# Filling and draining of a 32-graph attention pipeline: evictions against weight splits, two vector transfers, another order in the last graph

**Trace summary.** How to read it: one execution, slowest core, us unless ns; L and a number is a source line. 1 busy time by engine, 2 the same in 40 slices (tenths; PEclk the granted TensorE clock), 3 DMA queues, 4 the chain that set the end, 5 groups by cost and what they waited for, 6 DMA issues and landing times.

```text
span 1828.5 us, 47674 instructions
## 1 busy us (share of the span) xinstructions
PE 1806.6 (99%) x13992; PEld 1717.0 (94%) x13992; DVE 1631.8 (89%) x5291; ACT 1314.6 (72%) x3734; POOL 572.0 (31%) x852
## 2 busy tenths in 40 slices
PE   8999999999999999999999999999999999999997
PEld 8999999999999999999999999999999999999986
DVE  6899899999899999899998999998999988998986
ACT  4387777787777777767777777877777777777776
POOL 2333232333232332322332323332323323223322
PEclk9999999999999999999999999999999999999999
DMA  5222332222332232322223322223322223222222
GB/s 213 70 79 85 107 112 75 94 83 83 112 110 70 84 100 83 112 98 80 75 91 104 112 76 93 83 83 112 111 70 84 99 83 112 98 80 81 71 93 93
DMA packets 146029, 171.64 MB, mean 94 GB/s; under 512 B 9408, under 2 KB 132288, under 8 KB 145856
## 3 DMA queue, kind: packets, MB, share of 16 engines
q1 hardware_dynamic: 145984, 171.09, 27.9%
HBM read 57.80 MB, written 12.58 MB: 38 GB/s over the span
## 4 chain that ended last, share of the span: by engine, by line
PE 94%; DVE 3%; issue 1%; ACT 1%; DMA 1%; DVEq 0%; POOL 0%; ACTq 0%
PE ps_bank L1006 65%; PE ps_bank L1143 9%; PE ps_bank L1095 7%; PE ps_bank L1165 5%; PE ps_bank L1128 5%; PE ps_bank L1053 2%; PE ps_bank L1102 1%; DMA weight_room<-in_w 0%; DVE neg_t L949 0%; ACT prob L753 0%; DVE g_lo L884 0%; DVE any_t L957 0%; DVE z L839 0%; PE ps_bank L1038 0%; PE ps_bank L1174 0%
## 5 line engine op out<-in xcount | busy, mean ns | idle before, releaser
L762 ACT ACTIVATE prob<-prob,inv_sum 128x256 f32<-128x256 f32 x746 | 334.4, 502 | 149.7 <-DVE inv_sum L970 149.6
L753 ACT ACTIVATE prob<-neg_t,neg_max 128x256 f32<-128x256 f32 x768 | 382.8, 502 | 65.0 <-DVE neg_max L949 33.4
L949 DVE CUSTOM_DVE_ANT_0 neg_t<-ps_bank,adj_c 128x256 f32<-128x256 f32 x768 | 292.2, 418 | 51.8 <-PE ps_bank L1128 40.4
L773 ACT ACTIVATE prob_t<-ps_bank 128x512 f32<-128x512 f32 x384 | 224.7, 595 | 94.2 <-PE ps_bank L1143 86.0
L957 DVE TENSOR_REDUCE any_t<-neg_t 128x2 f32<-128x512 f32 x384 | 258.8, 675 | 0.3 <-issue 0.2
L1143 PE MATMUL ps_bank<-ident,prob 128*128 128x128 f32 x1536 | 217.5, 273 | 4.1 <-POOL prob L673 2.6
L658 POOL TENSOR_TENSOR h_lin_lo<-h_lin,h_lin_hi 128x384 fp32r<-128x384 f32 x128 | 121.1, 947 | 261.3 <-ACT h_lin_hi L726 261.3
L1143 PEld LDWEIGHTS ps_bank<-ident,prob 128*128 128x128 f32 x1536 | 179.8, 141 | 12.7 <-issue 5.8
L713 ACT ACTIVATE g_hi<-ps_bank 128x512 fp32r<-128x512 f32 x192 | 114.2, 595 | 89.7 <-PE ps_bank L1006 89.7
L1006 PE MATMUL ps_bank<-hT_hi,w_hi_left 128*128 128x256 f32 x576 | 167.5, 291 | 1.9 <-DVE hT_lo L811 1.5
L1006 PE MATMUL ps_bank<-hT_hi,w_lo_right 128*128 128x256 f32 x576 | 161.0, 280 | 0.0
(11 more groups left out here) (137 smaller groups left out, 5775.4 us busy)
## 6 DMA issues: line engine op xcount, KB each, us to landing
qk_stack<-qk_parts SPq DMA_DIRECT2D x384, 256.0 KB, 2.6
x_in<-in_x SPq DMA_DIRECT2D x32, 384.0 KB, 3.1
x<-in_x SPq DMA_DIRECT2D x32, 384.0 KB, 3.1
out<-acc SPq DMA_DIRECT2D x31, 384.0 KB, 2.5
adj_n<-in_adj SPq DMA_DIRECT2D x32, 256.0 KB, 2.8
adj_tr<-in_adj_t SPq DMA_DIRECT2D x32, 256.0 KB, 2.7
adj_c<-in_adj SPq DMA_DIRECT2D x32, 256.0 KB, 2.7
weight_room<-in_w SPq DMA_DIRECT2D x4, 576.0 KB, 4.2
```

Of the source, the lines that this page charges most:

```text
L753: ins = act.activation(prob[:, k % PROB_BUFS, i, :], neg_t[:, k % 2, i, :], ACT.Exp, bias=neg_max[:, col:col + 1], scale=-1.0, accum_out=r ...
L762: ins = act.activation(prob[:, k % PROB_BUFS, i, :], prob[:, k % PROB_BUFS, i, :], ACT.Copy, scale=row_scale[:, col:col + 1])
L773: act.activation(prob_t[:, :, 2 * pr:2 * pr + 2, qb * P:(qb + 1) * P], banks[BANK[step]][:, :].rearrange("p (a b m) -> p a b m", a=NB, b=2 ...
L949: ins = dve.tensor_tensor_reduce(neg_t[:, k % 2, i, :], banks[BANK[step]][:, i * NODES:(i + 1) * NODES], adj_c[:, qb, :], -2.0, BIG, ALU.a ...
```

**Starting point.**

| what | value |
|---|---|
| median of 3 runs | 1828.28 us (1825.51 to 1832.54) |
| profiled execution, its own time | 1830.25 us |
| its span | 1828.5 us |
| TensorE (PE) busy | 1806.6 us, 99% |
| VectorE (DVE) busy | 1631.8 us, 89% |
| ScalarE (ACT) busy | 1314.6 us, 72% |
| GpSimd (POOL) busy | 572.0 us, 31% |
| PE in the first and last fortieth of the span | 8 tenths, 7 tenths |
| chain that ended last | PE 94%, DVE 3%, ACT 1%, DMA 1%, issue 1% |

**Computes.**

```python
h = relu(layernorm(x))
for l in range(2):                                  # graph network
    u_left, u_right = h @ (h @ W_left[l].T).T / sqrt(H), h @ (h @ W_right[l].T).T / sqrt(H)
    u = u_left * triu(adj) + u_right * triu(adj, k=1).T
    e = exp(u) * adj
    att = e / (sum(e, axis=2) + 1e-10)
    h = relu(layer_norm(att @ (h @ W_lin[l].T + b_lin[l]), ln_a[l], ln_b[l]))
x = x + h
h = relu(layernorm(x))                              # attention, bias = adj + adj
scores = q @ k.T / sqrt(H) + 2 * adj
any_ = any(scores != 0, axis=-1)
p = nan_to_num(softmax(where(any_, scores, -inf)))
out = x + (p @ (h @ Wv.T + bv)) @ Wo.T + bo
```

**Modification.** In the first graph, ScalarE and VectorE evict the second G tile ahead of splitting the fourth weight, and the third tile ahead of the fifth; VectorE does further weight splits, and the first statistics of the next graph, later than before. The vectors come in two transfers: the two biases b_lin where all eight vectors stood, the other six after the sixth weight; H waits for the first, X for the second. In the last graph VectorE does the any-test of tile 11 and its scaling factor ahead of the low parts of O 0 and O 1, GpSimd scales tile 11 too, TensorE does the transposes P 10 and P 11 ahead of the two first parts of Y, and four groups of filler matmuls are added.

```diff
 WARM_LAST = {
-    119: (4, 9), 125: (6, 5), 129: (3, 5),
+    119: (4, 9), 125: (6, 5), 129: (3, 5), 148: (4, 3), 162: (3, 3), 163: (3, 2), 164: (7, 3),
 }
 TENSOR_LAST = (
...
-    (1, "S", 10), (1, "S", 11), (1, "P", 6), (1, "P", 7), (1, "P", 8), (1, "O", 1), (1, "P", 9), (1, "Y", 0, 0),
-    (1, "P", 10), (1, "Y", 1, 0), (1, "P", 11), (1, "O", 2, 0), (1, "O", 2, 1), (1, "Y", 0, 1), (1, "Y", 1, 1),
+    (1, "S", 10), (1, "S", 11), (1, "P", 6), (1, "P", 7), (1, "P", 8), (1, "O", 1), (1, "P", 9), (1, "P", 10),
+    (1, "Y", 0, 0), (1, "P", 11), (1, "O", 2, 0), (1, "Y", 1, 0), (1, "O", 2, 1), (1, "Y", 0, 1), (1, "Y", 1, 1),
 )
 SCALAR_FIRST = (
-    (0, "W", 0), (0, "T", 0, 0), (0, "T", 0, 1), (0, "W", 1), (0, "W", 2), (0, "G", 0, 0), (0, "W", 3),
-    (0, "G", 0, 1), (0, "W", 4), (0, "G", 0, 2), (0, "W", 5), (0, "HH", 0, 0), (0, "HH", 0, 1), (0, "E", 0, 0),
+    (0, "W", 0), (0, "T", 0, 0), (0, "T", 0, 1), (0, "W", 1), (0, "W", 2), (0, "G", 0, 0), (0, "G", 0, 1),
+    (0, "W", 3), (0, "G", 0, 2), (0, "W", 4), (0, "HH", 0, 0), (0, "W", 5), (0, "HH", 0, 1), (0, "E", 0, 0),
...
-    (1, "EX", 10), (1, "P", 7), (1, "EX", 11), (1, "P", 8), (1, "O", 1), (1, "P", 9), (1, "SC", 11), (1, "P", 10),
-    (1, "P", 11), (1, "O", 2, 0), (1, "O", 2, 1),
+    (1, "EX", 10), (1, "P", 7), (1, "EX", 11), (1, "P", 8), (1, "O", 1), (1, "P", 9), (1, "P", 10), (1, "P", 11),
+    (1, "O", 2, 0), (1, "O", 2, 1),
 )
 VECTOR_FIRST = (
     (0, "LNXa"), (0, "LNXb"), (0, "W", 0), (0, "T", 0, 0), (0, "T", 0, 1), (0, "W", 1), (0, "W", 2), (0, "G", 0, 0),
-    (0, "W", 3), (0, "G", 0, 1), (0, "W", 4), (0, "G", 0, 2), (0, "H", 0, 0), (0, "W", 5), (0, "H", 0, 1),
-    (0, "U", 0, 0), (0, "U", 0, 1), (1, "LNXa"), (0, "X", 0, 0), (0, "X", 0, 1), (0, "N", 0, 0), (0, "N", 0, 1),
-    (0, "T", 1, 0), (0, "T", 1, 1), (0, "W", 6), (0, "W", 7), (0, "G", 1, 0), (0, "G", 1, 1), (1, "LNXb"),
-    (0, "G", 1, 2), (0, "W", 8), (0, "H", 1, 0), (0, "H", 1, 1), (0, "U", 1, 0), (0, "U", 1, 1), (1, "T", 0, 0),
+    (0, "G", 0, 1), (0, "W", 3), (0, "G", 0, 2), (0, "H", 0, 0), (0, "W", 4), (0, "H", 0, 1), (0, "U", 0, 0),
+    (0, "U", 0, 1), (0, "W", 5), (0, "X", 0, 0), (0, "X", 0, 1), (0, "N", 0, 0), (0, "N", 0, 1), (0, "T", 1, 0),
+    (0, "T", 1, 1), (1, "LNXa"), (0, "G", 1, 0), (0, "W", 6), (0, "G", 1, 1), (1, "LNXb"), (0, "G", 1, 2),
+    (0, "W", 7), (0, "W", 8), (0, "H", 1, 0), (0, "H", 1, 1), (0, "U", 1, 0), (0, "U", 1, 1), (1, "T", 0, 0),
...
-    (1, "RS", 8), (1, "S", 10), (1, "R", 9), (1, "A", 10), (1, "RS", 9), (1, "O", 0), (1, "S", 11), (1, "R", 10),
-    (1, "RS", 10), (1, "O", 1), (1, "A", 11), (1, "R", 11), (1, "RS", 11), (1, "O", 2, 0), (1, "O", 2, 1),
+    (1, "RS", 8), (1, "S", 10), (1, "R", 9), (1, "A", 10), (1, "RS", 9), (1, "S", 11), (1, "R", 10), (1, "RS", 10),
+    (1, "A", 11), (1, "R", 11), (1, "RS", 11), (1, "O", 0), (1, "O", 1), (1, "O", 2, 0), (1, "O", 2, 1),
     (1, "Y", 0, 1), (1, "Y", 1, 1),
 )
 GPSIMD_FIRST = (
     (0, "LNXp"), (0, "MASK"), (0, "HL", 0, 0), (0, "HL", 0, 1), (0, "E", 0, 0), (0, "E", 0, 1), (0, "EL", 0, 0),
-    (0, "EL", 0, 1), (0, "X", 0, 0), (1, "LNXp"), (0, "X", 0, 1), (0, "HL", 1, 0), (0, "E", 1, 0), (0, "HL", 1, 1),
+    (0, "EL", 0, 1), (0, "X", 0, 0), (0, "X", 0, 1), (1, "LNXp"), (0, "HL", 1, 0), (0, "E", 1, 0), (0, "HL", 1, 1),
...
-    (1, "ACC"),
+    (1, "SC", 11), (1, "ACC"),
 )
 SYNC_FIRST = (
-    (0, "ldx"), (0, "W", 0), (0, "W", 1), (0, "W", 2), (0, "ldan"), (0, "ldat"), (0, "VEC"), (0, "W", 3),
-    (0, "W", 4), (0, "W", 5), (1, "ldan"), (0, "ldres"), (1, "ldx"), (0, "W", 6), (0, "W", 7), (0, "ldac"),
-    (0, "W", 8), (0, "W", 9), (1, "ldat"), (2, "ldx"), (0, "stack", 0), (1, "ldres"), (0, "stack", 1),
+    (0, "ldx"), (0, "W", 0), (0, "W", 1), (0, "W", 2), (0, "ldan"), (0, "ldat"), (0, "VEC", 0), (0, "W", 3),
+    (0, "W", 4), (0, "W", 5), (0, "VEC", 1), (1, "ldan"), (0, "ldres"), (1, "ldx"), (0, "W", 6), (0, "W", 7),
+    (0, "ldac"), (0, "W", 8), (0, "W", 9), (1, "ldat"), (2, "ldx"), (0, "stack", 0), (1, "ldres"), (0, "stack", 1),
...
                 elif kind == "VEC":
-                    sp.dma_start(vecs[:, :, :].rearrange("p i h -> p (i h)"),
-                                 vec[0:1, :].to_broadcast([P, VECTORS * H])).then_inc(vec_loaded, 16)
+                    part, sem = ((slice(0, LAYERS), bias_loaded), (slice(LAYERS, VECTORS), vec_loaded))[step[1]]
+                    sp.dma_start(vecs[:, part, :].rearrange("p i h -> p (i h)"),
+                                 vec[0:1, part.start * H:part.stop * H].to_broadcast([P, (part.stop - part.start) * H]))\
+                        .then_inc(sem, 16)
...
                     if isinstance(g, int) and g == 0:
-                        dve.wait_ge(vec_loaded, 16)
+                        dve.wait_ge(bias_loaded, 16)
...
                 elif kind == "X":
+                    if isinstance(g, int) and g == 0:
+                        dve.wait_ge(vec_loaded, 16)
+                        dve.sem_inc(passed, 1)
                     gnn_norm_stats(g, *step[1:])
```

More of the change, by code:

```diff
@@ L416, in build @@
         banks = [ctx.enter_context(nc.psum_tensor(f"ps_bank{i}", [P, 512], F32)) for i in range(8)]
+        bias_loaded = ctx.enter_context(nc.semaphore("bias_loaded"))
         vec_loaded = ctx.enter_context(nc.semaphore("vec_loaded"))
```

**Outcome.** New time over old: 0.9979, so close to no change.

| | before | after |
|---|---|---|
| median, 12 runs each | 1828.64 us | 1825.20 us |
| lowest to highest | 1825.51 to 1832.99 us | 1824.84 to 1825.57 us |
| profiled execution, own time / span | 1830.25 / 1828.5 us | 1824.84 / 1823.1 us |
| mean granted clock of the profiled execution | 0.998 | 1.000 |

The ratio is 0.9979, 95% interval 0.9970 to 0.9988: 3.4 us less, inside half a per cent. What strikes more is the scatter: 7.5 us before, 0.7 us after.

A forecast was written before the change was run, and what follows sets the result against it. TensorE was taken to bound the kernel almost everywhere, with gains only in filling and draining: 4.6 + 1.0 + 0.7 = 6.3 us, lowered to 5.8 us for later VectorE work, giving 1822.5 us; range 1818.5 to 1828.0 us.

The forecast's parts named there:

- Step 1: Filling, first graph: third G eviction over before H ends, so TensorE's 2.8 us wait ahead of U goes.
- Step 2: Filling, behind that wait: U's 18 matmuls leave the low clock, 4.94 us less 2 x 1.57, 1.8 us gained.
- Step 3: Draining: three new fillers ahead of the fifth score tile, near slow Y matmuls, transposes and scores; 1 us gained.
- Step 4: Draining: tenth transpose (0.43 us) moves into a wait ahead of Y, last eviction's wait (0.61 us) gets covered; about 0.7 us.
- Step 5: VectorE's any-test, residual statistics and weight parts come later and lose something: 5.8 us expected instead of the summed 6.3 us.
- The way to a slower kernel: Layer two: a VectorE weight part set back holds TensorE, second low-clock stretch; gain spent, 1.8 us twice, 1832 us.

**Why the prediction was right in its range and too large in its size.**

**The main cause.** Two things make the gain, both at the ends of the kernel. One wait of TensorE is gone: it stood for 2.3 to 2.8 us ahead of the first graph's U product, until a tile of G, one of U's factors, had been evicted behind a weight whose transfer came late. And TensorE no longer falls from 2.4 to 1.2 GHz beside its waits, which it did in some executions and not in others. The clock was tried by itself: with filler matmuls put into the old kernel's waits and nothing else moved, it took 1827.39 us beside 1830.18 us, 2.8 us less, at a mean clock of 1.000 in 10 of 11 runs; the old kernel reached that in none of 54. The moved bytes were tried by themselves too: with six of the eight vectors loaded behind the sixth weight instead of ahead of the fourth, and nothing else changed, the kernel took 1826.12 us beside 1829.87 us, 3.75 us less; there the wait and the low clock behind it go together.

Which of the two is the larger part of the measured 3.4 us is not settled. From the old kernel with its waits filled, 1827.39 us, to the full change's 1825.20 us in another job are 2.2 us, for the wait and the last graph's new order together. With the 2.8 us this makes 5.0 us and not 3.4, because the old kernel took 1830.18 us in the one job and 1828.64 us in the other. Taken from 1828.64 us, only 1.2 us would be the clock's, an estimate across jobs.

**The scatter of the kernel before was the clue.** In its 54 runs beside the experiments the time follows the mean granted clock:

| mean clock | runs | median us |
|---|---|---|
| 0.999 | 18 | 1828.5 |
| 0.998 | 23 | 1830.4 |
| 0.997 | 8 | 1831.5 |
| 0.996 | 3 | 1831.9 |
| 0.995, 0.994 | 1 each | 1833.0, 1835.5 |

A line through all of them has 1.34 us for each 0.001 and meets 1.000 at 1827.3 us, close to what the old kernel takes with its waits filled. In the job of the full change, three of the old kernel's twelve runs lie below that (1825.51, 1826.13 and 1826.89 us), so the line is not one for every job; why they were so fast is open. All twelve runs of the full change are at 1.000 and lie within 0.7 us. The Trainium skill, "TensorE: Matmul & The Clock Gate", section "What's actually happening", says that one and the same kernel runs 6, 11 or 14 matmuls at the low clock at its start, depending on the run. The trace shows the like behind a wait: U's 18 matmuls took 4.94 us in one execution and 3.38 us in another, both with the old filling.

**Step 1, the wait ahead of U goes (2.8 us): right, by the other half of the change.** I named the eviction order and the vector bytes together. Each was tried alone. With the vector split alone the fourth weight was there at 13.5 instead of 17.2 us and TensorE ran from G to the end of U without a break; the first output store came 4.43 us earlier. With the new eviction order alone 0.6 us of wait remained and the store came 3.26 us earlier. With both it came 4.24 us earlier (4.00 us where the last graph was left as before). So the split was enough, and the order is worth something only without it.

**Step 2, the low clock behind it goes (1.8 us): right for the profiled execution, too big for the median.** This is the term that was mis-sized. It was read from one execution, whose own time of 1830.25 us lay 1.6 us above the median of 12 and 2.0 above that of the three runs known then, and it was taken off the median. From profiled execution to profiled execution the change measured 5.4 us by their own times, close to the 5.8 us forecast: 4.24 us at the first store, where 4.6 us was forecast for the filling, and 1.2 us in the drain, where 1.7 us was. From median to median it measured 3.4 us, with an interval of about 2.2 to 5.5 us that leaves 5.8 us out. Another execution of the old filling had U at full clock and a wait of 2.3 us, and its first store was 2.0 us ahead: almost half of the head's 4.6 us was already absent there. A small part was a wrong price: U's 18 matmuls take 3.36 to 3.38 us at the full clock in three executions, and not twice the 1.57 us of nine others, so the low clock cost 1.6 us even in the one execution. The stated range reached from a gain of 9.8 us to one of 0.3 us, so it would have held most outcomes.

**Step 3, fillers in the drain (1.0 us): borne out for the one stretch that was counted.** The drain is counted here from the issue of the third-last graph's store to that of the last graph's first. With the same lists of the last graph it took 71.7 us with the low stretch at 1804 us, the old kernel's, and 70.5 us with fillers and no low stretch: 1.1 us. Left out was the second place. The prediction counted one of the four filler groups; the other three, eight matmuls, stand near 1808 to 1812 us, and in three other executions with the old last graph the clock fell at 1812 us. With that stretch alone the drain took 71.9 and 72.0 us, and with both 74.9 us. The last graph's part of the change alone gave 2.1 us by the medians, where 1.7 us was forecast for fillers and new order together; its interval, 0.2 to 3.7 us, does not tell the two apart. Nor do medians show the fillers beside the other changes: without them the change took 1825.86 us beside 1830.18 us, with them 1825.20 us beside 1828.64 us, a ratio of 0.9979 both times.

**Step 4, the moved transposes (0.7 us): the size borne out, for the last graph's new order as a whole.** The transposes, the any-test and the scaling of tile 11 were only moved together, so what the transposes alone are worth is not shown. Two kernels with the new filling and no new fillers, one with the old and one with the new order of the last graph, took 1826.76 and 1825.86 us, 0.9 us apart; their two fastest runs each, all at clock 1.000, are 0.7 us apart. They ran in two jobs, whose medians of the kernel before differ by 0.3 us the other way. With the old filling and fillers in the last graph, at the full clock, the drain took 70.5 us with the old order and 70.0 us with the new one.

**Step 5, the allowance of 0.5 us for work set back on VectorE: a loss of 0.2 to 0.4 us was found, elsewhere than expected.** It was found on GpSimd, not on TensorE's weights. The sixth weight's low part now runs while GpSimd multiplies the second attention block. GpSimd's timeline in the changed kernel:

```profile
24.34 1.32 POOL L652 TENSOR_TENSOR att<-att,adj_tr 128x256 f32<-128x256 f32 x1 [0.83 <-ACT att L721]
```

With the vector split alone, where that weight part runs earlier, the same instruction took 0.73 us:

```profile
24.46 0.73 POOL L652 TENSOR_TENSOR att<-att,adj_tr 128x256 f32<-128x256 f32 x1 [0.83 <-ACT att L721]
```

VectorE's instruction on that weight part runs from 23.73 us for 1.35 us in the changed kernel, 0.74 us of it beside GpSimd's, which takes 0.6 us longer. With the eviction order alone the two run beside each other for 0.6 us, and GpSimd's takes 1.17 us, 0.4 us longer. The matmuls that need its result took 1.48 instead of 1.15 us, and the first store came 0.2 us later (0.4 us where the last graph was left as before). The Trainium skill, "GPSIMD Engine Reference", section "1. Specifications", says that GpSimd shares its interfaces to SBUF with VectorE and that VectorE instructions with two SBUF inputs contend with it; the weight's low part is such an instruction, and the rows agree.

**The way to a slower kernel** that I named, a weight part holding up TensorE in layer two with a new low-clock stretch, did not happen: the clock was 1.000 in all runs.

**What stays open.** The median of the kernel before was 1828.64, 1829.87 and 1830.18 us in three jobs; whether chip or chance sets how often its clock falls was not tried, so the gain of the full change is 3.4 us where it was measured and may be nearer 5 elsewhere. In one and the same job the new filling alone gave 3.1 us and the new last graph alone 2.1 us, 5.2 us together. How much of the 2.8 us that the fillers gave comes from those in the filling and how much from those in the last graph was not tried, nor which of the last graph's four groups is needed.

**What to carry to other kernels.**

Where repeated runs of one kernel scatter by more than a few tenths of a per mille, list time against mean granted clock before sizing a change: a term read from one trace is worth its full size only against that execution's own time, and only its share of the runs against the median. Short waits of TensorE at the two ends of a kernel are cheap to fill with idle matmuls, and that alone took 2.8 us and most of the scatter off here. In a filling bound by transfers, look first for bytes that are not needed yet ahead of those that are.

**What the runs showed of the hardware that I had not expected.**

The granted clock can fall to 1.2 GHz without any long wait, and the same gap need not bring it down. Ahead of the fall at 1804 us the longest single wait was 1.0 us, with TensorE busy for 2.10 of the 4 us. In the profiled execution of the change without its fillers, TensorE was busy for 1.99 us of the same 4 us, with two waits of 1.0 us, and the clock stayed at 2.4 GHz. So no single execution shows what a gap costs; the counts over many do (clock 1.000 in 12 of 12 runs with the fillers and in 2 of 11 without). Nor does the wait of 2.3 to 2.8 us in the filling bring it down each time.

The fourth weight, 576 KB in a busy stretch, took 8.2 to 8.9 us from issue to landing in four executions of the same order of transfers (8.18, 8.56, 8.78 and 8.87 us). Between the slowest and the fastest of these, which both ran U at the full clock, U's start lay 0.7 us apart and the first store 0.8 us.
